# Two graph layers on one core: a looped kernel rewritten unrolled, with (A x) W and the epilogues stepped between units

**Profiler page.** One profiled execution on the slowest core, in us unless ns is written; L12 is line 12 of the kernel. 1 busy time (PEld: TensorE's weight loads), 2 busy tenths in 40 slices (PEclk: granted clock), 3 DMA queues, 4 the chain that ended last, 5 costly groups with the idle time before them and its releaser, 6 DMA issues.

```text
span 2298.1 us, 34465 instructions
## 1 busy us (share of the span) xinstructions
PE 2193.1 (95%) x9678; PEld 1801.4 (78%) x9678; DVE 1834.1 (80%) x1819; ACT 1617.9 (70%) x2329; POOL 173.6 (8%) x178
## 2 busy tenths in 40 slices
PE   8999999999999999999998999879999999999996
PEld 7888888888888888888886877658787777778775
DVE  6888696877666656687797988779898898989986
ACT  7888685766555545575686887767787687777875
POOL 0000000000000000000003112220202102021020
PEclk9999999999999999999998999899999999999998
DMA  9999797877776767688897998889998999999993
GB/s 342 341 343 340 257 352 244 295 269 264 232 256 202 252 192 221 215 306 279 277 375 259 384 342 320 283 302 391 331 390 320 373 360 327 372 337 379 362 327 134
DMA packets 199102, 697.99 MB, mean 304 GB/s; under 512 B 21441, under 2 KB 30017, under 8 KB 198977
## 3 DMA queue, kind: packets, MB, share of 16 engines
q1 hardware_dynamic: 197392, 692.21, 84.9%
q0 software_dynamic: 1152, 4.19, 0.5%
q10 hardware_dynamic: 432, 0.20, 0.0%
HBM read 692.32 MB, written 4.19 MB: 303 GB/s over the span
## 4 chain that ended last, share of the span: by engine, by line
issue 89%; POOL 7%; DMA 2%; ACT 1%; POOLq 0%; ACTq 0%
POOL var L319 5%; DMA out<-rows 2%; POOL half_rstd L329 1%; ACT rows L401 1%; ACT hi L380 0%; POOL mean L331 0%; POOL var L326 0%; POOL spread L323 0%; POOL var L324 0%; POOL spread L321 0%; POOL mean L320 0%; POOL rstd L332 0%; POOL shift L334 0%; ACT features L401 0%; ACTq L370 0%
## 5 line engine op out<-in xcount | busy, mean ns | idle before, releaser
L456 DVE TENSOR_TENSOR lo<-raw,hi 128x1024 fp32r<-128x1024 f32 x1064 | 1261.4, 1222 | 339.6 <-PE side L567 263.1
L567 PE MATMUL main<-hi,w_hi 128*128 128x512 f32 x2512 | 796.2, 399 | 71.0 <-ACT hi L380 63.0
L567 PE MATMUL main<-lo,w_hi 128*128 128x512 f32 x2512 | 786.8, 395 | 0.0
L567 PE MATMUL main<-hi,w_lo 128*128 128x512 f32 x2512 | 786.1, 395 | 0.0
L567 PEld LDWEIGHTS main<-hi,w_hi 128*128 128x128 f32 x2512 | 474.7, 191 | 180.1 <-ACT hi L380 73.0
L362 ACT ACTIVATE w_hi<-features 128x512 fp32r<-128x512 f32 (+3 forms) x328 | 230.5, 703 | 501.8 <-PE side L567 336.4
L567 PEld LDWEIGHTS main<-lo,w_hi 128*128 128x128 f32 x2512 | 477.0, 191 | 106.6 <-DVE lo L456 7.1
L380 ACT ACTIVATE hi<-raw 128x1024 fp32r<-128x1024 f32 x552 | 548.8, 1046 | 16.6 <-DMA raw<-AT 8.9
L567 PEld LDWEIGHTS main<-hi,w_lo 128*128 128x128 f32 x2512 | 479.6, 191 | 101.8
L376 ACT ACTIVATE hi<-raw 128x1024 fp32r<-128x1024 f32 x512 | 533.7, 1047 | 0.9 <-DMA raw<-AT 0.7
L456 DVE TENSOR_TENSOR lo<-partial,hi 128x1024 fp32r<-128x1024 f32 x248 | 288.7, 1222 | 45.7 <-ACT hi L380 44.9
(11 more groups left out here) (58 smaller groups left out, 342.1 us busy)
## 6 DMA issues: line engine op xcount, KB each, us to landing
raw<-AT SPq DMA_DIRECT2D x800, 512.0 KB, 4.9
raw<-A SPq DMA_DIRECT2D x264, 512.0 KB, 5.5
partial<-A SPq DMA_DIRECT2D x248, 512.0 KB, 5.5
partial<-x SPq DMA_DIRECT2D x8, 512.0 KB, 7.0
out<-rows POOLq DMA_DIRECT2D x8, 512.0 KB, 5.6
d_sb<-d ACTq DMA_DIRECT2D x1, 96.0 KB, 2.4
filt_sb<-filt ACTq DMA_DIRECT2D x1, 96.0 KB, 4.5
w_sb<-weight SPq DMA_DIRECT2D x1, 64.0 KB, 2.2
```

The costliest lines, as they stand in the source:

```text
L456: dve.tensor_tensor(lo[:, u % LO_RING, :], slots[which][:, u, :], hi[:, u, :].bitcast(F32), ALU.subtract).then_inc(lo_ready, 1)
L567: done = pe.matmul(into[n][:, b, :], weights[2 * w + op][k], tile[:, k * CHUNK + b * BANK:k * CHUNK + (b + 1) * BANK], start=start and k = ...
```

**Timings so far.**

- time, median of 3: 2300.74 us
- span of the profiled execution: 2298.1 us
- matmuls busy: 2193.1 us (95%), 9,678 instructions
- VectorE busy: 1834.1 us (80%)
- ScalarE busy: 1617.9 us (70%)
- GpSimd busy: 173.6 us (8%)
- HBM: 692.32 MB read, 4.19 MB written
- first 60 us: TensorE busy 50.66 us, 265 matmuls
- matmuls in 1200 to 1400, 1400 to 1600, 1600 to 1800 us: 776, 732, 824
- matmuls in 1800 to 2000, 2000 to 2200, 2200 to 2298 us: 818, 821, 324
- TensorE busy in 2200 to 2298 us: 75.75 us

**Computes.**

```python
def L0(x, d_list, U, Vt, weight, filt, bias):       # U = Vt = adj
    xw = x @ weight
    Vxw = Vt @ xw
    scale = jnp.sum(d_list * filt * d_list, axis=0)
    return U @ (scale[:, None] * Vxw) + bias
def L1(X, H):                                       # H = adj
    msg = jnp.matmul(H.T, X)
    inv_deg = 1.0 / H.sum(axis=0)
    inv_deg = jnp.where(jnp.isinf(inv_deg), 0.0, inv_deg)
    return msg * inv_deg[:, None]
x = _layernorm(x + L0(x, ...), axis=-1)             # adj 8192 x 8192, x 8192 x 128, f32
x = _layernorm(x + L1(x, adj), axis=-1)
```

**Patch.** The loops are gone: a list of all blocks is made when the program is built, and each engine's queue is written out unit by unit. Phase 1 multiplies with x itself; the weight W is applied to the finished chunk, in the same pass that turns it. The side sums are kept untransposed in `below` and added to the phase 2 sum before its one transpose. `raw` is a ring of 12 units, `lo` is written over it, `hi` is a ring of 7; a load waits for the matmuls of the unit 12 earlier. The weight splits stand in a ring of 4, are made two units ahead, and two phase 2 chunks that share them run interleaved. x1, the output of the first layer, is kept as its two halves, so phase 3 splits no weights, and its residual is added in two passes. GpSimd keeps the power alone; the other factors are VectorE's. `SP` issues the output stores, and each epilogue step has its own unit. The diff, cut:

```diff
+RAW_RING = 12
+HI_RING = 7
+W_RING = 4
+W_AHEAD = 2
+def schedule(NC):
+    blocks = [(1, 0, J, False) for J in range(NC)]
...
+    for I in range(2, NC, 2):
+        for J in range(I, NC):
+            blocks += [(2, I, J, False)] + [(2, I + 1, J, False)] * (J > I)
+    return blocks + [(3, c, J, False) for c in range(NC) for J in range(NC)]
...
+        def due(phase, n, after):
+            return ended.get((phase, n - after))
+        feats, x1_hi = twins("feats", N)
+        y, x1_lo = twins("y", N)
+        raw, lo = twins("raw", RAW_RING * CHUNK)
+        COPY, TURN, TAKE = 7, 5, 12
...
 SyncE
-                    elif not is_first(B):
-                        sp.wait_ge(lo_ready, UNITS * (B - back) + u + 1)
+                    if n >= RAW_RING:
+                        sp.wait_ge(unit_done, n - RAW_RING + 1)
...
 GpSimd
-                pool.tensor_tensor(var4[:, :], even[:, :, 2], odd[:, :, 2], ALU.add)
...
-                pool.tensor_tensor(half_rstd[:, :], var4[:, :], minus_half[:, :], ALU.pow).then_inc(factor_step, 1)
...
+            for e in range(2 * NC):
+                pool.wait_ge(var_ready, e + 1)
+                if e:
+                    pool.wait_ge(normed, e)
+                pool.tensor_tensor(rstd[:, :], var[:, :], minus_half[:, :], ALU.pow).then_inc(rstd_ready, 1)
 ScalarE
+            def split_features(m):
+                op, J, half = splits[m]
+                if m >= W_RING:
+                    act.wait_ge(unit_done, retire[m - W_RING])
...
+                    for m in splits_before.get(n, ()):
+                        split_features(m)
+                    act.wait_ge(raw_loaded[n % RAW_RING], 16 * (n // RAW_RING) + 16)
+                    if n >= HI_RING:
+                        act.wait_ge(unit_done, n - HI_RING + 1)
...
+                    for kind in (1, 2, 3):
+                        r = due(kind, n, COPY)
+                        if r is not None and not (kind == 2 and r > 0):
+                            copy_out(kind, r)
+                    for kind, after in ((2, TAKE + 11), (3, TAKE + 13)):
+                        r = due(kind, n, after)
+                        if r is not None:
+                            norm_rows(norm_no(kind, r), range(HALF))
...
 VectorE
+                    dve.tensor_tensor(slot(lo, n, RAW_RING), slot(raw, n, RAW_RING),
+                                      slot(hi, n, HI_RING).bitcast(F32), ALU.subtract).then_inc(lo_ready, 1)
+                    r = due(2, n, COPY)
+                    if r:
+                        add_below(r)
+                    r = due(3, n, TAKE)
+                    if r is not None:
+                        take_msg(r)
+                    r = due(3, n, TAKE + 1)
+                    if r is not None:
+                        add_x1_hi(r)
+                    r = due(3, n, TAKE + 2)
+                    if r is not None:
+                        add_x1_lo(r)
+                    for kind, after in ((2, TAKE + 1), (3, TAKE + 3)):
...
+                        r = due(kind, n, after + 4)
+                        if r is not None:
+                            variance(norm_no(kind, r))
+                        r = due(kind, n, after + 6)
+                        if r is not None:
+                            shifts(norm_no(kind, r))
...
 TensorE
+            def multiply_w(I):
+                pe.wait_ge(turn_ready, turn_no(1, I) + 1)
...
+                    done = pe.matmul(into[:, at], turn[:, at], w_sb[:, :], start=True, stop=True,
+                                     skip_group_check=True)
```

More of the change, by code:

```diff
@@ L51, in build @@
     NR = d.shape[1]
[L52 to L62, removed]
+    blocks = schedule(NC)
+    TOTAL = UNITS * len(blocks)
+    A_units = A.rearrange("(j u p) i -> j u p i", u=UNITS, p=P)
+    AT_units = AT.rearrange("(j u p) i -> j u p i", u=UNITS, p=P)
+    x_chunks = x.rearrange("(c t p) f -> c p t f", t=UNITS, p=P)
+    out_chunks = out.rearrange("(c t p) f -> c p t f", t=UNITS, p=P)
+    begins, ends, first_dual = {}, {}, {}
+    for b, (phase, I, J, dual) in enumerate(blocks):
+        begins.setdefault((phase, I), b)
+        ends[phase, I] = UNITS * (b + 1)
+        if dual:
+            first_dual.setdefault(I, b)
+    ended = {(phase, end): I for (phase, I), end in ends.items()}
+    def due(phase, n, after):
+        return ended.get((phase, n - after))
+    splits, retire, split_of, splits_before = [], [], {}, {}
+    for b, (phase, I, J, dual) in enumerate(blocks):
+        if phase == 3:
+            continue
+        for half in range(2):
+            for op in ((0, 1) if dual else (0,) if phase == 1 else (1,)):
+                mine = (op, J, half)
+                at = split_of.get((b - 1, half, op), 0)
+                if b == 0 or (b - 1, half, op) not in split_of or splits[at] != mine:
+                    at = len(splits)
+                    splits_before.setdefault(max(0, UNITS * b + HALF * half - W_AHEAD), []).append(at)
+                    splits.append(mine)
+                    retire.append(0)
+                split_of[b, half, op] = at
+                retire[at] = UNITS * b + HALF * half + HALF
     with ExitStack() as ctx:
@@ L98, in build @@
         ident = sb("ident", [P, P])
[L99 to L110, removed]
@@ L111, in build @@
-        side = [ctx.enter_context(nc.psum_tensor(f"side{p}", [P, HALVES, BANK], F32)) for p in range(2)]
-        main.append(side[0])
-        x_loaded = [sem(f"x_loaded{c}") for c in range(NC)]
+        stats = sb("stats", [P, UNITS, 6])
+        mean2 = sb("mean2", [P, UNITS])
+        gap = sb("gap", [P, UNITS])
+        var = sb("var", [P, UNITS])
+        rstd = sb("rstd", [P, UNITS])
+        minus_half = sb("minus_half", [P, UNITS])
+        shift = sb("shift", [P, UNITS])
+        early = rows[:, 1, :, :].rearrange("p t f -> p (t f)")
@@ new lines, in build, with flat, by_tile, main_of @@
+        d_sb = early[:, 0:NR * T].rearrange("p (r t) -> p r t", t=T)
+        filt_sb = early[:, NR * T:2 * NR * T].rearrange("p (r t) -> p r t", t=T)
+        acc = [ctx.enter_context(nc.psum_tensor(f"acc{q}", [P, HALVES, BANK], F32)) for q in range(4)]
+        def flat(q):
+            return acc[q][:, :, :].rearrange("p h n -> p (h n)")
+        def by_tile(q):
+            return acc[q][:, :, :].rearrange("p h (t f) -> p (h t) f", f=P)
+        def main_of(phase, I):
+            return 2 * (I % 2) if phase == 1 else I % 4
@@ L116, in build, with slot, turn_no, norm_no @@
+        def slot(tensor, n, ring):
+            return tensor[:, (n % ring) * CHUNK:(n % ring + 1) * CHUNK]
+        def turn_no(phase, I):
+            return (phase - 1) * NC + I
+        def norm_no(phase, I):
+            return (phase - 2) * NC + I
         small_loaded = sem("small_loaded")
         w_loaded = sem("w_loaded")
+        x_loaded = [[sem(f"x_loaded{c}_{h}") for h in range(2)] for c in range(NC)]
+        raw_loaded = [sem(f"raw_loaded{s}") for s in range(RAW_RING)]
         consts_ready = sem("consts_ready")
-        CONSTS = 6
@@ L140, in build @@
+        var_ready = sem("var_ready")
+        rstd_ready = sem("rstd_ready")
         norm_ready = sem("norm_ready")
-        scaled = sem("scaled")
         normed = sem("normed")
+        x1_hi_ready = sem("x1_hi_ready")
+        x1_ready = sem("x1_ready")
         deg_step = sem("deg_step")
+        stored = [sem(f"stored{k}") for k in range(2)]
+        COPY, TURN, TAKE = 7, 5, 12
+        DEG = ends[1, NC - 1] + 2 * UNITS
         block = ctx.enter_context(nc.Block())
-        x_turned_bank = side[1][:, :, :].rearrange("p h n -> p (h n)")
@@ L149, in build @@
[L149 to L265, removed]
-        def operands(phase, dual):
-            return slice(0, 2) if dual else slice(1, 2) if phase == 2 else slice(0, 1)
         @block.sync
         def _(sp):
-            sp.dma_start(w_sb[:, :], weight).then_inc(w_loaded, 16)
-            def load_x(c):
-                sp.dma_start(partial[:, c * CHUNK:(c + 1) * CHUNK].rearrange("p (t f) -> p t f", f=P),
-                             x_chunks[c]).then_inc(x_loaded[c], 16)
-            for c in range(XW_AHEAD):
-                load_x(c)
-            def load(phase, I, J, B, acc, dual, hooks, slot=None):
-                which, used, back = slot or (0, B, 1)
+            def load_x(c, h):
+                tiles = slice(h * HALF, (h + 1) * HALF)
+                sp.dma_start(by_row(feats, c)[:, tiles, :], x_chunks[c][:, tiles, :]).then_inc(x_loaded[c][h], 16)
@@ L285, in load @@
+            load_x(0, 0)
+            for b, (phase, I, J, dual) in enumerate(blocks):
                 units = A_units if phase == 3 else AT_units
                 for u in range(UNITS):
-                    if is_first(used) and which == 1:
-                        sp.wait_ge(released, NC + ((u + 1) * UNIT - 1) // CHUNK + 2)
-                    elif not is_first(B):
-                        sp.wait_ge(lo_ready, UNITS * (B - back) + u + 1)
```

(174 more changed lines are left out.)

403 lines of the change are left out of this document (154 added, 249 removed).

**Forecast.** TensorE was taken to set the pace up to about 1200 us, and DMA to limit phase 3 chunks after the rewrite. Savings: 2301 - 64 - 30 - 11 = 2196 us; predicted 2195, 8 in 10 between 2150 and 2240.

**Outcome.** Faster: a run takes 5.5% less time than it did.

The rewritten kernel takes 2174.07 us (median of 4 runs, 2174.0 to 2175.08) against 2300.89 us for the kernel before on the same chip: a ratio of 0.9451, 95% interval 0.9438 to 0.9465, or 126.8 us less. The profiled execution spans 2173.3 us.

A forecast was written before the change was run, and what follows sets the result against it.

The forecast's parts named there:

- The bursts as the main loss: After 1200 us: 143 us lost, in bursts at each finished chunk, with ScalarE waiting for GpSimd's factors (59.2 us in 7 chunks).
- Why the chain was long: Norm epilogue: a cold GpSimd of 7 to 9 us at each of 16 norms; steps many units after their inputs remove the waits.
- The wait that stays as a cost: Norms after the rewrite: VectorE waits for GpSimd's power, about two units after its input, mostly hidden by some six units' lead.
- VectorE full of weight splits between the bursts, a lag never made up: Between chunk ends: weight splits of 686 ns among the lo tiles fill VectorE; phase 3 without splits removes this cause.
- Loads as the floor of phase 3: Phase 3: full rate needs 393 GB/s, DMA averages about 385, so a chunk takes 87 us instead of 95, 64 us saved.
- What lies ahead: Before phase 3: phase 2 gives back some 30 of its 60 us, the head about 8, dropped side transposes a few more.
- the head: Start of the kernel: without x W it is about 8 us shorter.

**Why the prediction was right, and where it was not.**

The forecast was 2195 us (2150 to 2240) against 2300.74; measured were 2174.07 us, 126.8 us less than the kernel before, where 105 had been forecast.

**The bursts as the main loss: right.** The forecast said that the time after 1200 us was lost at the ends of chunks, where ScalarE stands in its queue waiting for GpSimd's factors of the norm, so that no new hi tiles come (the rounded half of each unit of 128 x 1024, which VectorE needs for the lo half and TensorE for its matmuls). The main cause of the gain is that this circle is gone: in the middle of the old kernel a GpSimd tensor_tensor of 128x8 elements took 7.98 us, against 0.20 us at its end, since it was held until VectorE ran out of work, which happened only when ScalarE stopped for that very GpSimd result. With the norm's small factors moved to VectorE in the old kernel, so that VectorE itself waits for GpSimd's one remaining operation (7.1 us in 14 places), and nothing else but the place of the statistics changed, the time fell from 2300.4 to 2205.5 us: 95 of the 127 us. TensorE's waits from 1500 to 2150 us fell from 45.0 to 8.7 us.

**Why the chain was long: wrong.** The forecast took GpSimd's first operation for a cold start and the greater distance between steps for the cure. But after 57 us without work the same operation took 0.20 us at the old kernel's end, and after 20 us without work 7.99 us in phase 2, so it was no cold start. With the old kernel's phase 3 norms put 4 units further back the time stayed (2298.9 us, ratio 0.9993, interval over 1), and the GpSimd operation grew from 7.98 to 13.13 us. With the old chain of factors put back into the new kernel, nine units of distance kept, the operation took 10.20 us and the kernel 18 us more. What held GpSimd was mainly the lo subtraction, which reads raw and hi: GpSimd's operation ended 0.06 or 0.07 us after the last of a run of them. In the new kernel with the old chain and the weight splits put back, four small GpSimd operations ran at 0.20 to 0.21 us each beside a VectorE addition with one input in PSUM, and the next, which started with the lo tiles, took 6.43 us. The Trainium skill states who keeps out whom ("SBUF — State Buffer", "Who interferes with whom": two SBUF inputs on VectorE contend with a GpSimd read, and the lock is exclusive). The traces agree on that, but the page has the lock held for one instruction, and here the hold lasted through a whole run, nine instructions in the new kernel with the old chain. No run changed the number of SBUF inputs alone. Distance helped only in phase 2, where the neighbour chunk's reads from PSUM let GpSimd in: in the new kernel with the old chain and the weight splits put back, norms three units nearer cost 38 us, nearly all before phase 3.

**The wait that stays as a cost: turned round.** The forecast counted VectorE's wait for GpSimd's one remaining operation (the variance to the power -0.5) among what remains to be paid, mostly covered by a lead. It was covered: TensorE waited for nothing from 1500 to 2150 us, while VectorE waited 10.7 us in seven chunks. But this wait also bounds how long GpSimd can be held: its operation took 3.69 us in each of these chunks, 1.5 us past the second lo tile. So it belongs to the cure.

**VectorE full of weight splits between the bursts, a lag never made up: right in direction.** With the weight splits alone put back into phase 3 of the new kernel the time rose by 15 us (2189.5 us). Together with the old chain it rose by 49 us, where 18 and 15 alone add up to 33: much of what the splits cost comes from the lead that they take when GpSimd is held. A full VectorE was not the main loss: moving the factors onto it in the old kernel raised its busy time from 1834.1 to 1848.3 us and still gave the 95 us.

**Loads as the floor of phase 3: wrong, and the number close.** The forecast took 385 GB/s, the mean of 16 windows of 10 us of the old kernel with full DMA share, as the limit of the loads, and got 64 x 1.36 = 87 us a chunk. The mean isn't quite in the rows (the 15 windows with a share of 0.96 or more average 383), and it was no limit: eight of these windows moved 401 to 412 GB/s. The chunk takes 87.9 us, but by TensorE: from 1500 to 2150 us ScalarE waited 115.1 us for TensorE and 6.0 us for loads. That the number came out is luck. A pair of matmuls takes 0.453 us in the new kernel's timeline, so a unit takes 1.36 us. The forecast had 1.33, from 1,349 matmuls in 300 us, but only 1,295 of these belonged to the product; the others were 48 shorter transposes and 6 that zero the side banks. The eight transposes of a chunk put in 0.9 us: around them 2.26 us pass from the matmul pair at 1722.38 to the third one after it, instead of 1.36. So a chunk is 64 x 1.36 + 0.9 = 87.9 us. The loads followed at 386 GB/s, which is 524,288 bytes every 1.36 us: no more was asked of them.

**The sizes.** Phase 3 gave 76 us from its first load to the end, where 64 were forecast: the old chunks took 96.2 us, not 95, and the early ones in which the last norms of phase 2 fell were slower still. What lies ahead gave 49 us, where 41 were forecast; 6 of them are the head, forecast at 8. Of the 127 us, the factors (95, in the old kernel), the splits (15, in the new one) and the head (6) are measured; they have no common base, so they need not add up. What a part is worth depends on the rest: the old chain of factors costs only 18 us in the new kernel. Old chain, splits and nearer norms together bring back 87 of the 127 us (2260.7 us). The other 40, the head's 6 among them, lie in what no run took back: the rings and the unrolling, the order of the phase 2 blocks, the side sums kept untransposed, and x W taken off the head.

**What to carry to other kernels.**

When a small GpSimd operation in the middle of a kernel takes tens of times what it takes in the tail, compare its end with the end of VectorE's run of work: if they coincide, GpSimd is being held, and more distance only lengthens the hold unless something within it lets GpSimd in. Let VectorE wait for the GpSimd result, close behind its input, or keep the small work off GpSimd; an engine further down that waits for GpSimd while it feeds VectorE closes a circle. Full DMA share is not proof of a DMA limit: ask whom the first engine behind the loads waits for.

**What was not expected of the hardware.**

- A 128x8 tensor_tensor on GpSimd took 0.20 us alone, and 7.98, 10.20, 11.40 or 13.13 us beside back-to-back VectorE tensor_tensors with two SBUF inputs, each time until 0.06 or 0.07 us after these stopped. They did not slow it by a share: they kept it out, over several instructions in a row (nine in one case), not for one instruction only.
- Where the run of lo tiles was followed by a VectorE tensor_tensor with one input in PSUM (1214.02 us), GpSimd's held operation ended 0.14 us after the start of that one. Four more took 0.20 to 0.21 us each beside such an operation.
- What was not settled: when GpSimd gets in between two VectorE instructions. The power, 1.64 us at the end of a kernel, took 2.58 us beside two lo tiles and ended 0.39 us after them, so most of it ran while they did; in the kernel after it took 3.69 us and ended 1.5 us after them (1741.13 + 3.69 against 1740.97 + 2.35), as if it had waited for both.
- Two kernels with the same phase 3 chunk (95.0 and 95.1 us) had GpSimd operations of 11.40 and 7.99 us: how long GpSimd is held did not set the cost.
